# One transformer layer over 32 sequences: another order of the attention tasks, attention masks in 32x32 tiles, and part of the value product in 32-wide tiles

**Trace summary.** How to read it: one execution, slowest core, us unless ns; L and a number is a source line. 1 busy time by engine, 2 the same in 40 slices (tenths; PEclk the granted TensorE clock), 3 DMA queues, 4 the chain that set the end, 5 groups by cost and what they waited for, 6 DMA issues and landing times. The chain is left out here.

```text
span 3001.5 us, 83138 instructions
## 1 busy us (share of the span) xinstructions
PE 2668.5 (89%) x32904; PEld 1793.9 (60%) x32904; DVE 1795.5 (60%) x5503; ACT 1091.1 (36%) x1898; POOL 752.9 (25%) x998
## 2 busy tenths in 40 slices
PE   2899899899999899899899994299999999999998
PEld 1566666666666566566666663166656565666666
DVE  4556556556556556566566556775767667675720
ACT  0343343343343343433333431143333434343343
POOL 1011111121121121121121100134444453434543
PEclk9999999999999999999999998599999999999999
DMA  2000000010010010010000001001020211101020
GB/s 71 11 23 24 17 24 23 17 28 18 17 28 18 18 29 16 19 28 16 21 26 16 23 9 45 15 29 59 30 64 28 65 46 49 64 28 61 30 67 29
DMA packets 51568, 93.71 MB, mean 31 GB/s; under 512 B 7980, under 2 KB 36728, under 8 KB 51096
## 3 DMA queue, kind: packets, MB, share of 16 engines
q0 software_dynamic: 18432, 50.36, 5.9%
q1 hardware_dynamic: 32792, 38.52, 3.9%
HBM read 55.29 MB, written 33.55 MB: 30 GB/s over the span
## 5 line engine op out<-in xcount | busy, mean ns | idle before, releaser
L985 PE MATMUL S_ps<-hT,w 128*128 128x512 f32 x1024 | 478.4, 614 | 15.1 <-ACT hT L694 12.1
L998 PE MATMUL O_ps<-w,hid 128*128 128x256 f32 x2048 | 460.3, 379 | 0.0
L496 POOL DMA_INDIRECT rows<-in_tok_table,idx_now x128 | 129.4, 1011 | 1171.5 <-PE M_ps L883 928.0
L998 PEld LDWEIGHTS O_ps<-w,hid 128*128 128x128 f32 x2048 | 383.0, 190 | 62.5 <-issue 15.3
L1096 DVE TENSOR_REDUCE mxL<-S_ps 128x16 f32<-128x2048 f32 x128 | 293.0, 2289 | 155.8 <-PE S_ps L804 155.8
L632 ACT ACTIVATE PT<-S_ps 128x2048 f32<-128x2048 f32 x128 | 240.3, 1878 | 279.0 <-PE S_ps L772 279.0
L705 ACT ACTIVATE hid<-S_ps,b 128x512 f32<-128x512 f32 x256 | 175.3, 687 | 425.4 <-PE S_ps L985 408.5
L985 PEld LDWEIGHTS S_ps<-hT,w 128*128 128x128 f32 x1024 | 190.0, 194 | 223.5 <-issue 212.1
L828 PEld LDWEIGHTS O_ps<-bdV,PT 128*64 128x64 f32 x7680 | 249.2, 138 | 53.4 <-issue 47.5
L665 ACT ACTIVATE bdV<-M_ps 64x256 f32<-64x256 f32 x256 | 98.8, 386 | 490.7 <-PE M_ps L900 489.2
L828 PE MATMUL O_ps<-bdV,PT 128*64 128x34 f32 x7680 | 263.6, 225 | 1.9 <-DVE loc L1112 1.9
(11 more groups left out here) (237 smaller groups left out, 4248.5 us busy)
## 6 DMA issues: line engine op xcount, KB each, us to landing
h_rows<-h SPq DMA_DIRECT2D x64, 256.0 KB, 2.1
w<-in_w SPq DMA_DIRECT2D x16, 1024.0 KB, 5.9
rows<-in_tok_table,idx_now POOLq DMA_INDIRECT x128, 3.5
out_rows<-orow,idx_cur POOLq DMA_INDIRECT x128, 2.4
PT<-in_tables SPq DMA_DIRECT2D x1, 1024.0 KB
b<-in_b SPq DMA_DIRECT2D x8, 128.0 KB, 4.9
hrow<-h_rows,idx_next POOLq DMA_INDIRECT x64
hrow<-h_rows,idx_cur POOLq DMA_INDIRECT x64
```

Of the source, the lines that this page charges most:

```text
L985: mm = nc.tensor.matmul(S_ps[:, m % 2, 0:GT * P], w1[:, c, m * P:(m + 1) * P], hT[g % 2][:, c, :], start=c == 0, stop=c == KC - 1)
L998: mm = nc.tensor.matmul(O_ps[:, q % 2, 0:D], hid[:, m, q * P:(q + 1) * P], w2[:, m, :], start=m == 0, stop=m == FC - 1)
```

**Old kernel.**

| | before |
|---|---|
| time, median of 3 | 3000.45 us (2997.2 to 3000.47) |
| profiled execution | 3003.33 us, span 3001.5 us |
| PE busy | 2668.5 us (89%) |
| PEld busy | 1793.9 us (60%) |
| DVE busy | 1795.5 us (60%) |
| ACT busy | 1091.1 us (36%) |
| POOL busy | 752.9 us (25%) |
| PE busy between 300 and 1500 us, each 200 us | 185 to 186 us |
| granted TensorE clock in the same stretches | 0.98 to 0.99 of full speed |

**Computes.**

```python
h = tok_table[x] * 16 + pos_table * 16 + seg_table[seg] * 16       # D = 256
xn = layernorm(h)
Q, K, V = xn @ wq, xn @ wk, xn @ wv                    # 16 heads of 16
local = softmax(mask(Q K^T / 4)) @ V                   # window of 64, blocks of 64
GQ, GK, GV = xn @ wgq, pool(xn @ wgk), pool(xn @ wgv)  # 8 heads of 16, 64 latents
rem = softmax(mask(GQ GK^T / 4)) @ GV @ r_out_w
h = h + (sigmoid(Q . gate_local_w) * local + sigmoid(Q . gate_remote_w) * rem) @ w_out
scores = layernorm(h) @ centroids.T                    # balanced choice of one expert a token
h = h + expert_ffn(layernorm(h))                       # 256 -> 1024 -> 256, gelu
```

**Patch.**

`ORDER` becomes another list, the masks of rounds 0 to 5 are written with sixteen 32x32 matmuls in place of eight 64x64 ones, and the value product uses 32-wide column tiles for query tiles 0 and 3. The vector work that splits the round-5 maxima has a list entry of its own (`SPLR`), and the first sequences go through a run of the list with i = -2 in place of code written out.

```diff
         ORDER = [
-            ("ET", 0, 1), ("ET", 1, 1), ("ML", 0, 0), ("OUT", 1, -1), ("RO", 0, -1), ("IDX", 0, 3),
-            ("S", 0, 0), ("G", 0, 1), ("RT", 1, -1), ("POOLX", 0, 1), ("EMB", 0, 2),
-            ("S", 1, 0), ("PK", 0, 1), ("GET", 0, 3), ("Q", 0, 1), ("MT", 0, -1), ("RO", 1, -1), ("EMB", 1, 2),
-            ("S", 2, 0), ("GET", 1, 3), ("K", 0, 1), ("WO", 0, -1), ("WO", 1, -1), ("MT", 1, -1), ("EMB", 2, 2),
-            ("S", 3, 0), ("GET", 2, 3), ("Q", 1, 1), ("PV", 0, 1), ("WO", 2, -1), ("WO", 3, -1), ("EMB", 3, 2),
-            ("S", 4, 0), ("GET", 3, 3), ("K", 1, 1), ("O", 0, 0), ("STATS", 0, 2),
-            ("S", 5, 1), ("O", 1, 0), ("OUT", 0, 0),
-            ("S", 6, 1), ("V", 0, 1), ("V", 1, 1), ("NORM", 0, 2),
-            ("S", 7, 1), ("O", 2, 0),
-            ("S", 8, 1), ("V", 2, 1), ("V", 3, 1), ("RT", 0, 0),
+            ("GET", 3, 2), ("G", 0, 1), ("RO", 0, -1), ("ML", 0, 0), ("OUT", 1, -1), ("IDX", 0, 3),
+            ("S", 0, 0), ("Q", 0, 1), ("RT", 1, -1), ("POOLX", 0, 1), ("EMB", 0, 2),
+            ("S", 1, 0), ("GET", 0, 3), ("K", 0, 1), ("RO", 1, -1), ("MT", 0, -1), ("EMB", 1, 2),
+            ("S", 2, 0), ("WO", 0, -1), ("WO", 1, -1), ("MT", 1, -1), ("PK", 0, 1), ("EMB", 2, 2),
+            ("S", 3, 0), ("GET", 1, 3), ("Q", 1, 1), ("PV", 0, 1), ("WO", 2, -1), ("EMB", 3, 2),
+            ("S", 4, 0), ("GET", 2, 3), ("K", 1, 1), ("WO", 3, -1), ("O", 0, 0), ("STATS", 0, 2),
+            ("S", 5, 1), ("O", 1, 0), ("V", 0, 1), ("OUT", 0, 0),
+            ("S", 6, 1), ("V", 1, 1), ("V", 2, 1), ("SPLR", 0, 1),
+            ("S", 7, 1), ("O", 2, 0), ("V", 3, 1), ("NORM", 0, 2),
+            ("S", 8, 1), ("ET", 0, 2), ("ET", 1, 2), ("RT", 0, 0),
             ("S", 9, 1), ("O", 3, 0), ("SPLIT", 0, 1),
         ]
...
+        def pe_small_masks(pe, into, mask):
+
+            for n in range(NG):
+                own_ = slice(QW * n, QW * (n + 1))
+                for a in range(NG):
+                    nc.tensor.matmul(into(S_ps[QW * a:QW * (a + 1), n, :]), identb[own_, own_], mask(own_, (n - a) % NG),
+                                     start=True, stop=False)
+
...
-                pe_masks(pe, lambda x: x, lambda a, rows_: lreach[rows_:rows_ + W, :])
+                pe_small_masks(pe, lambda x: x, lambda rows_, turn: lreach[rows_, turn % 2, :])
...
-                pe_masks(pe, lambda x: x.rearrange("p (b n) -> p b n", n=P),
-                         lambda a, rows_: reach[rows_:rows_ + W, :].unsqueeze(1).to_broadcast([W, NB // 2, P]))
+                pe_small_masks(pe, lambda x: x.rearrange("p (b n) -> p b n", n=P),
+                               lambda rows_, turn: reach[rows_, turn % 2, :].unsqueeze(1).to_broadcast([QW, NB // 2, P]))
...
+            wide = W if t in (1, 2) else QW
             for p in range(NP + LP):
                 for back in (1, 0):
-                    for a in range(2):
-                        x = 2 * t + a
+                    for a in range(P // wide):
+                        x, q = 2 * t + a * wide // W, a * wide % W
                         if p >= NP and back or x < back:
                             continue
                         if p < NP:
-                            weights, vals = PT[:, p, x - back, W * back:W * (back + 1)], bdV[par][:, x - back, p, :, :]
+                            weights, vals = PT[:, p, x - back, W * back + q:W * back + q + wide], bdV[par][:, x - back, p, :, :]
                         else:
-                            weights, vals = PL[:, p - NP, W * x:W * (x + 1)], bdL[par][:, p - NP, :, :]
-                        mm = nc.tensor.matmul(O_ps[W * a:W * (a + 1), t % 2, 2 * OW * p:2 * OW * (p + 1)], weights,
+                            weights, vals = PL[:, p - NP, W * x + q:W * x + q + wide], bdL[par][:, p - NP, :, :]
+                        mm = nc.tensor.matmul(O_ps[wide * a:wide * (a + 1), t % 2, 2 * OW * p:2 * OW * (p + 1)], weights,
                                               vals.rearrange("p j d -> p (j d)"), start=back == 1 or x == 0 or p >= NP,
                                               stop=back == 0)
...
             elif name == "NORM":
-                if m is not None and ("ET", 1) in [x[:2] for x in m.tasks]:
-                    dve.wait_ge(s_misc, m.done("ET", 1))
+                if m.prev:
+                    dve.wait_ge(s_mA, m.out_before("ET", 1))
```

More of the change, by code:

```diff
@@ L35 @@
 W = 64
+QW = 32
 SEP = 102
@@ L79, in constants @@
                 pick[32 * g + PIECES * (2 * c + j):32 * g + PIECES * (2 * c + j + 1), c, j, :] = 1.0
+    turned = lambda a, n: np.stack([np.roll(a, QW * g, 0) for g in range(n)], 1)
     f = lambda a: np.ascontiguousarray(a.reshape(P, -1).astype(np.float32))
-    cols = [f(ident), f(parity), f(own), f(i), f(band), f(lat), f(np.roll(lat, W, 0)), f(before), f(lane), f(reach), f(lreach), f(pick)]
+    cols = [f(ident), f(parity), f(own), f(i), f(band), f(turned(lat, NG)), f(before), f(lane), f(turned(reach, 2)), f(turned(lreach, 2)), f(pick)]
     digit = np.arange(1, RADIX, dtype=np.int64)[None, :] << (32 - BITS * (1 + np.arange(DIGITS, dtype=np.int64)))[:, None]
@@ L124, in tower @@
         band = sb("band", [P, 2, P], BF16)
-        latm = sb("latm", [P, 2, TS, NL], BF16)
+        latm = sb("latm", [P, NG, TS, NL], BF16)
         csum = sb("csum", [P, E])
@@ L221, in tower @@
         mp = sba("mp", [P, TS, P])
-        reach = sba("reach", [P, 2 * W], BF16)
-        lreach = sba("lreach", [P, S], BF16)
+        reach = sba("reach", [P, 2, 2 * W], BF16)
+        lreach = sba("lreach", [P, 2, S], BF16)
         pick = sba("pick", [P, KC + 1, 2 * W], BF16)
@@ L234, in tower @@
         stage = PT[:, :, :, :].rearrange("p a b k -> p (a b k)")
-        c_band, c_lat, c_latx, c_before, c_lane, c_reach, c_lreach, c_pick = (
+        c_band, c_lat, c_before, c_lane, c_reach, c_lreach, c_pick = (
             stage[:, int(at[n] - at[KEPT]):int(at[n + 1] - at[KEPT])] for n in range(KEPT, len(widths)))
@@ L240, in tower @@
         xf, xw, xs = (stage[0:SEQS, 6144 + S * n:6144 + S * (n + 1)] for n in (1, 2, 3))
-        woutT = stage[:, 3072:3072 + KC * D].rearrange("p (c n) -> p c n", c=KC)
-        ones = stage[:, 3584:3584 + P]
+        woutT = stage[:, 3584:3584 + KC * D].rearrange("p (c n) -> p c n", c=KC)
+        ones = stage[:, 6144 + S:6144 + S + P]
         wvs = PL[:, 0, :].rearrange("p (c n) -> p c n", c=KC)
@@ L362, in run @@
         def run(eng, iteration):
+            iteration(-2, 2)
             iteration(-1, 3)
@@ L376, in __init__ @@
                 self.tasks = tasks_of(i)
-                known = [x for j in range(-1, i if isinstance(i, int) else 1) for x in tasks_of(j)]
+                known = [x for j in range(-2, i if isinstance(i, int) else 1) for x in tasks_of(j)]
                 more, every = (0, []) if isinstance(i, int) else (i - 1, tasks_of(1))
@@ L491, in gather_rows @@
             pool.wait_ge(s_idx, bb + 1)
-            if m is not None:
+            if m is not None and m.prev:
                 pool.wait_ge(s_misc, m.done(*m.next_task("GET", t)) - 1)
@@ L498, in gather_rows, with power0 @@
                 bass.IndirectOffsetOnAxis(idx_now[:, par, t:t + 1], 0)).then_inc(s_rows[t], 16)
-        def power0(pool, bb, par, m=None):
+        def power0(pool, bb, par, m):
             pool.wait_ge(s_var0, bb + 1)
@@ L503, in power0 @@
                                     op=ALU.pow).then_inc(s_rs0, 1)
-            if m is not None and m.prev:
+            if ("V", TS - 1) in [x[:2] for x in m.prev]:
                 pool.wait_ge(s_mA, m.out_before("V", TS - 1))
@@ L587, in _ @@
             nc.gpsimd.memset(mixc[:, :, :, :], 0.0).then_inc(s_score, 2)
-            for t in range(TS):
+            for t in range(TS - 1):
                 gather_rows(pool, 0, 0, t)
-            power0(pool, 0, 0)
-            for t in range(TS):
-                gather_rows(pool, 1, 1, t)
             def iteration(i, r):
@@ L782, in pe_scores @@
                 stand(pe)
-                pe_masks(pe, lambda x: x.rearrange("p (t j n) -> p t j n", t=TS, j=2),
-                         lambda a, rows_: latm[rows_:rows_ + W, int(rows_ != W * a), :, :].unsqueeze(2).to_broadcast([W, TS, 2, NL]))
+                pe_small_masks(pe, lambda x: x.rearrange("p (t j n) -> p t j n", t=TS, j=2),
+                               lambda rows_, turn: latm[rows_, turn, :, :].unsqueeze(2).to_broadcast([QW, TS, 2, NL]))
                 for t in range(TS):
@@ L874, in pe_item @@
                 if name == "G":
-                    pe.wait_ge(s_mA, m.out("ET", 1))
+                    pe.wait_ge(s_mA, m.out_before("ET", 1))
                 w = {"Q": wq, "K": wk, "G": wgq}[name]
@@ L1089, in dve_item @@
                                             negate=True).then_inc(s_mx, 1)
[L1090 to L1094, removed]
                 else:
@@ L1097, in dve_item @@
                                             AX.X, ALU.max, negate=True).then_inc(s_mx, 1)
+            elif name == "SPLR":
```

(12 more changed lines are left out.)

**After the run.** Change in run time: -0.25%.

The changed kernel takes 2991.57 us (median of 16 runs, 2985.44 to 3003.64) against 2999.07 us before (16 runs, 2996.76 to 3002.16). The ratio is 0.9975, 95% interval 0.9968 to 0.9982: 7.5 us faster, where 74 us were forecast. The time lies 9.6 us above the upper bound of the forecast range, 2982 us.

What follows compares the result with a forecast made beforehand. The prediction took TensorE to bound the attention part. Masks 1.3, value product 0.6 and order 0.4 us a sequence sum to 2.3 us, x 32 = 74 us, so 2927 us, between 2875 and 2982 us.

Steps and rivals of the forecast that it cites:

- each term: Attention part: TensorE, busy 185 of each 200 us, is the bound, so each saving per sequence counts 32 times.
- Masks in sixteen small tiles: Masks of six rounds: one pass of 32x32 tiles instead of two saves 0.2 to 0.25 us a round, 1.3 us a sequence.
- The reading that weight loads start under 4 ns apart: Masks: eight weight loads, mean 92 ns, kept the loader busy 118 ns, so the queue starts small tiles quickly enough.
- The value product gains 0.3 us a tile: Value product: four tiles halve each load but double the records; 0.3 us each taken, 0.6 us a sequence.
- 30 ns for each extra record: Value product: 32-wide tiles don't overlap, 160 extra records cost 4.8 us a sequence, ending near 3110 us; chance of slower 0.11.
- The order gains 0.4 us net: New task order: shorter waits for maxima and ScalarE's copies, against new wait at ML and delayed maxima; net 0.4 us.
- The loss at the copy of ML: Ahead of round 0: RO, 1.05 us, no longer covers the copy of ML, about 0.8 us of new wait.
- The wait for ScalarE's copy of K: New order: the waits for ScalarE's copies, 0.7 us, are partly removed.
- The wait for VectorE's maxima: 1.2 us a sequence, where only one value product fills the time; V beside it should remove most.
- delay the maxima of round 8: VectorE in the new order: NORM now delays the maxima of round 8, a loss given no size of its own.
- The side: Whole kernel: faster, with chance 0.84, against 0.05 within 0.2% and 0.11 slower.

**Why the prediction was wrong.**

The main cause: the matmuls did get shorter, but two costs take back most of the gain. The new order makes TensorE wait longer and costs 24 us, where it was to gain 13. And the instruction supply, which can't follow the new bursts of short matmuls, takes back all that the 32-wide products gain (some 55 us against 46 us in the profiled runs).

By parts: the 32x32 masks by themselves make the old kernel 30 us faster (2973.25 against 3002.96 us). The 32-wide value products add nothing to that (2975.4 us), and hardly anything in the new order (ratio to before 0.9975 with them, 0.998 without). The new order costs 24 us where the products are 64-wide: 2996.91 us with the masks in the new order, 2973.25 us with them in the old. -30 + 24 and about -1.5 for the products is the measured -7.5 us. The forecast had -42, -13 and -19 us for masks, order and products; of the 66 us that are missing, 37 are the order, 18 the products and 12 the masks.

- **TensorE bounds the attention part, so each term counts for every sequence.** Right. Every undisturbed sequence went as its sum of TensorE's work and waits: 54.02 us before, 51.9 us after. That this fall of 2.1 us is near the 2.3 that were forecast is luck, as two errors cancel: masks and products gave 1.15 + 1.5 us where 1.3 + 0.6 were forecast, and the order took 0.57 us where it was to give 0.4.
- **Masks in sixteen small tiles save 1.3 us a sequence, as small tiles can start nearly at once.** Right in mechanism, slightly too large: 0.19 us a round, 1.15 us a sequence, 30 us in the kernel. The reading that weight loads start under 4 ns apart carried this step; the sixteen mask matmuls of a round start within 54 ns, 3.6 ns apart. The Trainium skill says the same in "TensorE: Matmul & The Clock Gate", section "Measured speedup vs the span model": about 4 ns for each further tile of a pack. The trace agrees as far as the starts go.
- **The value product gains 0.3 us a tile, as double the records might be paid for by shorter loads.** Failed, and in an unusual way. The span of a tile fell by 0.9 us, three times the forecast: 160 records in 1.52 us, 9.5 ns each, with no sign of the 30 ns for each extra record that were feared as the worst case (it counted 160 extra records a sequence; the products have 144 and the masks 48). But it costs what the forecast had no term for: 320 instructions are used up in 1.5 us. TensorE then stops, for nothing that any engine or semaphore releases, 33.9 us in all, and three times the granted clock fell to 1.2 GHz for 6.5 us behind a stop. Stops, lower clock (some 3.6 us more in each of those three sequences) and a longer turn of the loop (7.1 us instead of 5.4 us above an even sequence, six times) are 33.9 + 11 + 10 = 55 us against a gain of 46 us. The 31 sequences are 6 us longer in the profiled runs than with 64-wide products, so this sum is 3 us too high.
- **That it is the supply of instructions and not the 32-wide products** was shown from three sides. With the products left 32-wide and a wait put in the middle of that of tile 3, the stops inside it vanished, while some 20 us of stops elsewhere stayed. With all products 64-wide and 144 tiny matmuls a sequence in one run, stops of 39.7 us came up; with the same matmuls in two shorter runs, 4 us. And in the changed kernel all 31 stops of over 0.3 us in the products and in round 5 ended 1.1 to 1.5 us after a 16 KB packet of the instruction queue had ended, though such packets come only every 6.3 us. The stops also stand at the same matmul in every pass of the loop and shift by one to three records when a few instructions are added further up. A wait just ahead of the burst, in contrast, left the long stop as it was. The Trainium skill describes in "Runtime: NRT & Kernel Launch", section "Instruction fetch mechanics", a queue refilled in blocks of 256 instructions, and holds that the fetch is hidden, as instructions are dispatched more slowly than they come in. The fixed places agree with such blocks, and so do the packets: 6,144 more matmuls with their weight loads brought 48 more, one for 256 instructions; the hiding doesn't hold here, where 320 instructions go in 1.5 us, and the measurement decides.
- **The order gains 0.4 us net.** Failed: it costs 0.57 us of every even sequence (53.44 against 52.87 us, both with small masks and 64-wide products), and 24 us in the kernel; the profiled spans differ by 19 us, of which 15 lie in the 31 sequences and 6 behind the last, less 2 ahead of the first. Why the part behind the last sequence is longer was not looked into. Its single terms can be read from the waits of one sequence, first of the kernel before, then of the new order with 64-wide products:

```profile
PE S_ps L737 <- DVE mxL L1096: 1.2, 1, 1.2
PE M_ps L872 <- ACT Kt L655: 0.5, 1, 0.5
```

```profile
PE S_ps L738 <- DVE mxL L1102: 1.2, 2, 0.8
PE S_ps L746 <- ACT peak L647: 0.8, 1, 0.8
PE M_ps L894 <- DVE h L1194: 0.7, 1, 0.7
PE M_ps L877 <- ACT Kt L656: 0.5, 1, 0.5
```

  With the waits for ScalarE's other copies (0.9 us before, 0.5 us after) that is 2.6 us before and 3.7 us after. The loss at the copy of ML was forecast and came as forecast (0.8 us). The wait for ScalarE's copy of K was said to shrink and stayed at 0.5 us, and the new neighbours brought one that was not seen: PK waits 0.7 us for VectorE to empty the bank of WO, two tasks ahead.

  The wait for VectorE's maxima was to be mostly removed by V beside the value product, and stayed at 1.2 us. Here the forecast had the place and the cause wrong. The wait stood ahead of round 7, behind V 0 and V 1 and not behind a value product, and VectorE came late: it started the maxima of round 6 without idle time at 462.66, 1.0 us after TensorE had gone on from their scores, as the split of the round-5 maxima and OUT stood ahead of them. Its lines (start, length, idle before), first before, then in the new order with 64-wide products, where the two are the maxima of rounds 6 and 8:

```profile
462.66 2.28 DVE L1096 TENSOR_REDUCE mxL<-S_ps 128x16 f32<-128x2048 f32 x1
```

```profile
457.90 2.29 DVE L1102 TENSOR_REDUCE mxL<-S_ps 128x16 f32<-128x2048 f32 x1 [0.76 <-PE S_ps L813]
...
467.22 2.29 DVE L1102 TENSOR_REDUCE mxL<-S_ps 128x16 f32<-128x2048 f32 x1 [1.51 <-PE S_ps L813]
```

  The new order cured that: VectorE now stands idle before each of them, so NORM does not delay the maxima of round 8 either, as was feared. What is left is filling that is too short. From the end of a round's scores to the next round it takes 2.6 us even so; V 1 and V 2 fill 2.2 of it (0.4 us of wait ahead of round 7), and the tasks that now follow round 8, ET and RT, fill only 1.8 (0.8 us ahead of round 9). Against the 1.0 us more of waits, 0.27 us come back at each of two value products that V follows instead of a score round (0.46 against 0.73 us from the last group to the next start). That leaves 0.5 of the 0.57 us.
- **The range and the chances.** The side was right, the size was not, and the side came from the masks alone: their 30 us outweigh the 24 us of an order that was forecast as a gain. Each term was checked against TensorE's time alone. No part of the range stood for a limit that is hardly in the profile of before at all: TensorE stopped there only at the turn of the loop (26.6 us), because nothing ran densely enough to meet it elsewhere.

**What to carry to other kernels.**

Smaller tiles can shorten TensorE's work even where records double, but count the instructions and how fast they are used up: a run of some 300 within 1.5 us met a limit here that runs of half the length hardly did (40 against 4 us of stops), and a pause in front of the run left the long stop while one inside it removed it. A stop for which the profile names no releaser can be checked against the packets of the instruction queue. Before tasks are moved into a wait, see from the timeline where it stands, and whether the engine that is waited for starts late or the filling is too short; here the first was cured and the second made. Run the parts of a composite change alone; here one part was worth four times the whole.

**What the runs showed of the hardware.**

- TensorE went through 160 records of 128x32 tiles with 34 columns in 1.52 us, 9.5 ns each, weight loads included; in 128x64 tiles 80 records took 2.46 us, 31 ns each.
- Blocks of instructions came as 16 KB packets, 48 more of them for 12,288 instructions more, 256 each. Where TensorE had run out of instructions, it went on 1.1 to 1.6 us after such a packet had ended, at the turn of the loop 1.7 to 2.1 us after (changed kernel).
- Idle matmuls of two columns in 128x32 tiles, strewn among 128x64 ones, cost 32 ns each (96 in a product that took 5.53 instead of 2.46 us); in 32x32 tiles among themselves about 10 ns (1.4 us for 144). That the mixing of tile widths is to blame was not isolated.
- A stop of 1.2 to 2.3 us was followed in some places by 7 to 10 us at the lower clock, so that it cost more than its own length; after others of the same length the clock stayed at 2.4 GHz. With the idle matmuls strewn into the products the clock fell twice a sequence with no stop ahead of it (mean 0.87 against 0.99). What decides was not settled.
